# A mixed kernel of two attentions and two feed-forward layers: the first chunk of the gate projection read ahead and split by quarters, and a bias matmul on 128 rows

## What was changed

The space of the query weights (`xo_Wq`) is kept until the gate projection is over. In the cross attention's last steps, after all query projections, chunk 0 of `x1_turned` is read into it. The gate projection takes all its chunks of x from there, and the first one is worked on by quarters (one k of 128 rows of the product each). In the masked attention `trow` and `ones` have 128 partitions; GpSimd clears `trow`, and the two rows are loaded over the zeros.

```diff
-        cross_attention(nc, a, x_in, ctx_in, x1, xt_d, wg_d, big, scal, ident, neghalf)
-        quantized_ffn(nc, a, ctx_in, x1, xt_d, wg_d, x2, raw_up, raw_gate, keys_d, bias_d, big, scal, ident, neghalf)
+        first_x = top.enter_context(nc.semaphore("first_x"))
+        with ExitStack() as early:
+            wq = early.enter_context(nc.sbuf_tensor("xo_Wq", [P, 2, KD * INNER], F32R, side="right"))
+            cross_attention(nc, a, x_in, ctx_in, x1, xt_d, wg_d, wq, first_x, big, scal, ident, neghalf)
+            quantized_ffn(nc, a, ctx_in, x1, xt_d, wg_d, wq, first_x, early, x2, raw_up, raw_gate, keys_d, bias_d, big, scal, ident, neghalf)
...
+                    if s == N:
+                        sp.wait_ge(q_full, N)
+                        for i in range(2):
+                            sp.wait_ge(xt_stored[i], 16 * NB * NTE // 2)
+                        sp.dma_start(wq[:, 0, 0:KD * CT].bitcast(F32), xt_d[0]).then_inc(first_x, 16)
...
+                before.close()
...
-        if turned is not None:
-            xf = ph.sb("xf", [P, 2, KD * CT])
...
+        first_int, first_hi, first_lo = ph.sem("first_int"), ph.sem("first_hi"), ph.sem("first_lo")
...
-                    load_rows(0, 0)
+                    sp.wait_ge(first_x, 16)
+                    sp.sem_inc(xi_ready[0], 16)
...
+                def high_first():
+                    act.wait_ge(first_x, 16)
+                    act.wait_ge(xq_stored[0], 16)
+                    for k in range(KD):
+                        cols = slice(k * CT, (k + 1) * CT)
+                        ins = act.activation(xi[:, 0, cols], xf[:, 0, cols], ACT.Copy, scale=scal[:, I_X:I_X + 1])
+                        ins.then_inc(first_int, 1)
+                        act.wait_ge(first_int, k + 1)
+                        act.activation(xs[:, 0, 0, k, :], xi[:, 0, cols], ACT.Copy).then_inc(first_hi, 1)
+                    act.sem_inc(x_int, 1)
+                    act.wait_ge(first_hi, KD)
+                    act.sem_inc(x_hi, 1)
+
                 if turned is not None:
-                    high_part(0, 0, 0)
+                    high_first()
 
...
+                def low_first():
+                    for k in range(KD):
+                        dve.wait_ge(first_hi, k + 1)
+                        dve.tensor_tensor(xs[:, 0, 1, k, :], xi[:, 0, k * CT:(k + 1) * CT], xs[:, 0, 0, k, :].bitcast(F32), ALU.subtract).then_inc(first_lo, 1)
+                    dve.wait_ge(first_lo, KD)
+                    dve.sem_inc(x_lo, 1)
+
                 if turned is not None:
-                    low_part(0, 0)
+                    low_first()
...
-                    pe.wait_ge(x_lo, c + 3)
+                    if not (first and turned is not None):
+                        pe.wait_ge(x_lo, c + 3)
...
+                            if first and turned is not None and j == 0:
+                                pe.wait_ge(first_lo, k + 1)
...
-        trow = ph.sb("trow", [2, B, S], F32R)
-        ones = ph.sb("ones", [2, P], F32R)
+        trow = ph.sb("trow", [P, B, S], F32R)
+        ones = ph.sb("ones", [P, P], F32R)
...
-            sp.dma_start(trow[:].bitcast(F32), split_d.rearrange("b a s -> a b s")).then_inc(t_ready, 16)
+            sp.wait_ge(trow_cleared, 1)
+            sp.dma_start(trow[0:2].bitcast(F32), split_d.rearrange("b a s -> a b s")).then_inc(t_ready, 16)
...
+            pool.memset(trow[:].rearrange("p b s -> p (b s)").bitcast(F32), 0.0).then_inc(trow_cleared, 1)
```

More of the change, by code:

```diff
@@ L229, in jobs_of_block, with cross_attention @@
     return [("k", m) for m in range(NPAIR)] + [("v", t, h) for t in range(len(block.tiles)) for h in range(2)]
-def cross_attention(nc, a, x_in, ctx_in, x1, xt_d, wg_d, big, scal, ident, neghalf):
+def cross_attention(nc, a, x_in, ctx_in, x1, xt_d, wg_d, wq, first_x, big, scal, ident, neghalf):
     xn_d = nc.dram_tensor("xn_parts", (B, P, 2, KD, S), F32R).ap()
@@ L236, in cross_attention @@
     with Phase(nc, "xo", leaf=False) as top:
-        wq = top.sb("Wq", [P, 2, KD * INNER], F32R)
         wo = top.sb("Wo", [P, 2, NPAIR * D], F32R)
         project_context(nc, a, x_in, ctx_in, xn_d, k_d, v_d, wg_d, wq, wo, ident, neghalf)
-        attend_pairs(nc, a, x_in, xn_d, k_d, v_d, x1, xt_d, wq, wo, big, scal, ident, neghalf)
+        attend_pairs(nc, a, x_in, xn_d, k_d, v_d, x1, xt_d, wq, wo, first_x, big, scal, ident, neghalf)
 def project_context(nc, a, x_in, ctx_in, xn_d, k_d, v_d, wg_d, first, second, ident, neghalf):
@@ L585, in _, with attend_pairs @@
                         turn(n)
-def attend_pairs(nc, a, x_in, xn_d, k_d, v_d, x1, xt_d, wq, wo, big, scal, ident, neghalf):
+def attend_pairs(nc, a, x_in, xn_d, k_d, v_d, x1, xt_d, wq, wo, first_x, big, scal, ident, neghalf):
     SEG = [(0, TEXT), (TEXT, S)]
@@ L1190, in scalar_step, with quantized_ffn @@
             act.activation(self.place(par, half, m, 0), self.turned[m][:], ACT.Copy).then_inc(self.hi_done, 1)
-def quantized_ffn(nc, a, ctx_in, x1, xt_d, wg_d, x2, raw_up, raw_gate, keys_d, bias_d, big, scal, ident, neghalf):
+def quantized_ffn(nc, a, ctx_in, x1, xt_d, wg_d, wq, first_x, before, x2, raw_up, raw_gate, keys_d, bias_d, big, scal, ident, neghalf):
     xq = nc.dram_tensor("xq", (NCH, P, KD * CT), I16).ap()
@@ L1205, in quantized_ffn @@
                     wg = low.sb("wg", [P, KF, 2, KD, P], F32R)
-                    project(nc, "pg", xq, lambda part, k, j: wg[:, j, part, k, :], raw_gate, big, S_G, I_G, scal, chunk, turned=xt_d, fetch=(wg, wg_d), meanwhile=lambda ph: Meanwhile(
+                    project(nc, "pg", xq, lambda part, k, j: wg[:, j, part, k, :], raw_gate, big, S_G, I_G, scal, chunk, turned=xt_d, xf=wq[:, :, 0:KD * CT].bitcast(F32), first_x=first_x, fetch=(wg, wg_d), meanwhile=lambda ph: Meanwhile(
                         nc, ph, a["L0_ffn_w_up"], a["L0_ffn_w_down"], wu, wd_parts, ident))
+                before.close()
                 gate = gates.enter_context(nc.sbuf_tensor("qf_gate", [P, NCH * KF * CT], I16, side="right"))
@@ L1238, in scale_of, with project @@
     c.wait()
-def project(nc, name, xq, w, raw, big, scale, inverse, scal, chunk, raw_gate=None, gate=None, sq_d=None, turned=None, fetch=None, meanwhile=None):
+def project(nc, name, xq, w, raw, big, scale, inverse, scal, chunk, raw_gate=None, gate=None, sq_d=None, turned=None, xf=None, first_x=None, fetch=None, meanwhile=None):
     NBANK = 4
@@ L2025, in masked_attention @@
         r_ready, c_ready = [ph.sem(f"r_ready{i}") for i in range(NR)], [ph.sem(f"c_ready{i}") for i in range(NC)]
-        m_ready, traw_ready, t_high, t_low, t_stored, t_ready, ones_made = (
-            ph.sem(n) for n in ("m_ready", "traw_ready", "t_high", "t_low", "t_stored", "t_ready", "ones_made"))
+        m_ready, traw_ready, t_high, t_low, t_stored, t_ready, ones_made, trow_cleared = (
+            ph.sem(n) for n in ("m_ready", "traw_ready", "t_high", "t_low", "t_stored", "t_ready", "ones_made", "trow_cleared"))
         stat_done, mv_ready, var_ready, rstd_ready, shift_ready, xn_ready, spacer_d, spacer_p, spacer_a = (
```

## The computation

```python
def _L0_ffn_ref(x, w_gate, w_up, w_down):          # x: layernorm of the residual
    x = act_qdq(x)                                 # 16-bit integers, one scale for the whole tensor
    up = act_qdq(x @ lpbq_dequant(w_up).T)
    gate = act_qdq(x @ lpbq_dequant(w_gate).T)
    ...
def _L1_xattn_ref(q, k, v1, mask, W1, b1, W2, b2): # q: layernorm of the residual; k = v1 = ctx
    qp = _proj(q, W1, b1, W2, b2)
    kp = _proj(k, W1, b1, W2, b2)
    qk = jnp.einsum('bqd,bkd->bqk', qp, kp) * scale + mask
    return jnp.einsum('bqk,bkd->bqd', softmax(qk), v1)
```

## Where the time went without the edit

| what | value |
|---|---|
| time, median of 3 runs | 3376.46 us (3371.82 to 3381.22) |
| the profiled execution's own time, its span | 3377.16 us, 3375.4 us |
| TensorE busy | 3161.2 us, 94% |
| VectorE, ScalarE, GpSimd busy | 58%, 49%, 23% |
| last matmul before the gate projection ends | 1237.7 us |
| a 128x512 copy of ScalarE (L1410), reduction of VectorE (L1450) | 0.60 us, 0.69 us |
| one piece of gate weights (L1320) | 512 KB, 12 of them |
| clear of 128x2048 by GpSimd in the masked attention (L2331) | 1.815 us |
| first statistics reach GpSimd in the masked attention (L2097) | at 2325.64 us; it is free from 2320.7 |

### Its profile

The page is one execution under the profiler, slowest core; times in us unless marked ns, Lnnn a source line. Parts: engine busy times, 40 slices in busy tenths (PEclk is TensorE's granted clock), DMA queues, the critical chain, the costliest instruction groups (busy, mean ns, idle before and its releaser), DMA issues. The chain is left out here.

```text
span 3375.4 us, 51188 instructions
## 1 busy us (share of the span) xinstructions
PE 3161.2 (94%) x16792; PEld 2696.3 (80%) x16792; DVE 1962.9 (58%) x3422; ACT 1667.3 (49%) x3204; POOL 789.5 (23%) x881
## 2 busy tenths in 40 slices
PE   7999979999999969999996798997979999999998
PEld 6988969999999958887884576885857888888886
DVE  3245549999999955557888995554752222222211
ACT  3132249999999943336776785564721111111110
POOL 0000038888888830000000200003700000000000
PEclk9999989999999989999997898998989999999999
DMA  6487755555555545556666686444831110001000
GB/s 187 120 253 228 224 171 165 170 177 173 170 165 173 157 150 198 179 172 203 226 218 219 215 265 218 158 161 165 251 116 60 38 35 24 31 26 38 32 25 13
DMA packets 370165, 503.46 MB, mean 149 GB/s; under 512 B 58940, under 2 KB 237420, under 8 KB 366032
## 3 DMA queue, kind: packets, MB, share of 16 engines
q1 hardware_dynamic: 356458, 473.37, 44.6%
q0 software_dynamic: 4768, 18.88, 1.7%
q10 hardware_dynamic: 8720, 8.41, 0.7%
HBM read 292.86 MB, written 174.11 MB: 138 GB/s over the span
## 5 line engine op out<-in xcount | busy, mean ns | idle before, releaser
L2592 DVE SCALAR_TENSOR_TENSOR lf_hT<-lf_hb,lf_hT 128x512 fp32r<-128x512 f32 x128 | 88.5, 691 | 571.6 <-ACT lf_hT L2668 571.6
L2668 ACT ACTIVATE lf_hT<-lf_hb 128x512 fp32r<-128x512 f32 x128 | 76.5, 598 | 669.2 <-PE lf_py L192 639.6
L768 POOL TENSOR_TENSOR at_prob<-at_prob,at_rec 128x308 f32<-128x308 f32 (+1 forms) x256 | 261.3, 1042 | 87.6 <-DVE at_rec L808 87.3
L908 ACT ACTIVATE at_prob<-at_sc,at_nm 128x77 f32<-128x77 f32 (+1 forms) x1024 | 277.6, 385 | 7.3 <-DVE at_nm L795 4.9
L190 PE MATMUL lf_hb<-lf_xT,lf_w 128*128 128x512 f32 x512 | 204.7, 400 | 1.3 <-DVE lf_hT L2592 1.3
L192 PE MATMUL lf_hb<-lf_xT,lf_w 128*128 128x512 f32 x512 | 203.5, 398 | 0.0
L190 PE MATMUL lf_py<-lf_w,lf_hT 128*128 128x512 f32 x512 | 203.1, 397 | 0.0
L192 PE MATMUL lf_py<-lf_w,lf_hT 128*128 128x512 f32 x512 | 203.1, 397 | 0.0
L191 PE MATMUL lf_hb<-lf_xT,lf_w 128*128 128x512 f32 x512 | 203.0, 396 | 0.0
L191 PE MATMUL lf_py<-lf_w,lf_hT 128*128 128x512 f32 x512 | 202.6, 396 | 0.0
L801 DVE TENSOR_REDUCE at_sums<-at_prob 128x4 f32<-128x308 f32 (+1 forms) x256 | 166.1, 676 | 17.7 <-ACT at_prob L908 17.5
(11 more groups left out here) (334 smaller groups left out, 9229.3 us busy)
## 6 DMA issues: line engine op xcount, KB each, us to landing
at_kr<-k_rows SPq DMA_DIRECT2D x256, 128.0 KB, 2.9
at_qs<-at_qst SPq DMA_DIRECT2D x512, 64.0 KB, 2.0
raw_gate<-pg_stage SPq DMA_DIRECT2D x96, 256.0 KB, 2.0
pu_rg<-raw_gate SPq DMA_DIRECT2D x96, 256.0 KB, 3.2
raw_up<-pu_stage SPq DMA_DIRECT2D x96, 256.0 KB, 2.1
om_raw<-raw_up SPq DMA_DIRECT2D x48, 512.0 KB, 4.5
dn_raw<-raw_up SPq DMA_DIRECT2D x48, 512.0 KB, 3.8
xn_parts<-pr_xturned SPq DMA_DIRECT2D x32, 512.0 KB, 5.0
```

Of the source, the lines that this page charges most:

```text
L768: ins = pool.tensor_tensor(prob[:, i, :, lo:hi], prob[:, i, :, lo:hi], rec[:, z, g, :].unsqueeze(2).broadcast_to([P, 2 * NTE, hi - lo]), A ...
L908: ins = act.activation(prob[:, i, m, lo:hi], sc[n % 2][:, m, lo:hi], ACT.Exp, bias=nm[:, n % 2, g, m:m + 1])
L2592: dve.scalar_tensor_tensor(hT[:, i, 1, :], hb[i][:], 0.0, hT[:, i, 0, :].bitcast(F32), ALU.max, ALU.subtract).then_inc(h_done, 1)
L2668: act.activation(hT[:, m % 2, 0, :], hb[m % 2][:], ACT.Relu).then_inc(h_hi, 1)
```

## On the chip

Run time stayed within half a per cent, down by 0.37%.

| what | before | after |
|---|---|---|
| time, median of 7 runs | 3376.39 us (3371.82 to 3381.22) | 3363.89 us (3359.61 to 3366.48) |
| the profiled execution's span | 3375.4 us | 3364.4 us |
| last turning matmul of the cross attention | 1237.3 | 1234.4 |
| gate projection, first to last matmul | 1254.3 to 1528.9 (274.6 us) | 1243.5 to 1524.6 (281.1 us) |
| masked attention, first turning to last value matmul | 2328.3 to 2470.8 (142.5 us) | 2325.6 to 2459.4 (133.8 us) |

The change made the kernel 12.5 us faster: the ratio is 0.9963, with an interval of 0.9953 to 0.9973. The masked attention gives 8.7 us of it. The gate projection starts 10.8 us earlier, but its last matmul comes only 4.3 us earlier. The two profiled spans differ by 11.0 us: of the 4.3 us, 2.7 are left where the masked attention begins.

The account below looks back on a forecast made before the run. The prediction took TensorE to bound both the start of the gate projection and the masked attention. From 3376.5 us it took off 8 and 8.5 us, giving 3360 us, range 3353 to 3368.

Parts of the forecast that it names:

- The bias matmul: Masked attention: on 128 rows both steps behind it become 0.12 us; 9.3 us over 32 matmuls, or 11; counted as 8.5.
- The clear of the padded rows: Masked attention: clearing takes GpSimd about 3.6 us while it waits for the first statistics, so it costs nothing.
- The earlier start: Gate projection: first quarter ready near 1245, first piece of weights landing near 1246.3, so TensorE starts 8 us earlier.
- As the rest of the stage keeps it busy, 8 us are kept, perhaps 0.5 less: Gate projection: TensorE runs on after its start, so 8 us stay gained, perhaps 0.5 less if dequantized up-weight rows come late.
- the term that the forecast had put at 0.5: Gate projection: possible loss of 0.5 us if the dequantized rows of the up weights come late.

## Afterwards

### Why the prediction held, and which step of it failed

The forecast was 3360 us, 16.5 us faster, of which 8.5 us from the masked attention and 8 us from the gate projection. Measured were 12.5 us. The main cause of the gain is the bias matmul on 128 rows: alone it took the kernel from 3376.31 to 3367.61 us, 8.7 us. All the rest of the change alone, with the bias matmul on two rows, gave 5.9 us; of these, 2.8 us came in a kernel with nothing but the new place of the query weights. Each of these parts has an interval of about 3 us to either side, so that the sum of 8.7 and 5.9, 14.6 us, agrees with 12.5.

**The bias matmul (forecast 8.5 us, measured 8.7).** The forecast was that a matmul on 2 rows among matmuls on 128 lengthens the steps about it, and that padding it to 128 rows takes that away, less what turns into other waits. That is what the runs show; that the size agrees to 0.2 us is closer than they resolve (the interval is 4 to 10 us). The step into the matmul fell from 0.20 to 0.12 us, the two behind it from 0.31 and 0.22 to 0.12. That is 0.37 us for each of 32, 11.8 us in all (the forecast had put it at 11 with all three steps). The stage became 8.7 us shorter; behind its first matmul TensorE's waits for other engines grew from 9.6 to 11.9 us, as the forecast had allowed for. With 64 rows in place of 2 the steps stayed at 0.21, 0.31 and 0.23 us. The Trainium skill, "TensorEngine Tiling (Array Packing)", section "Tiling Modes", states that changing the tiling mode drains TensorE, and lists modes of 128, of 64 and of 32 rows. If a matmul on 64 or on 2 rows counts as such a change and one on 128 does not, the traces agree with it: 0.37 to 0.38 us for each of the first two, none for the third. That it is this drain no run here shows.

**The clear of the padded rows (forecast: costs nothing).** It took GpSimd 3.51 us of idle time. In the kernel with the bias matmul alone the masked attention's first turning matmul came 17.3 us after the last matmul of the stage before, against 17.2 before the change. In the profile of the whole change it came 18.1 us after; in two other kernels with the same clear (the late pieces of weights, and the chunk worked on in one piece) it came 17.2 us after, so the 0.9 us are not the clear's.

**The earlier start (forecast 8 us; measured 7.9 us from the end of the attention).** The forecast was that with the chunk in place, and worked on by quarters, TensorE starts when the first piece of weights lands. Counted from the last turning matmul, which ends the cross attention, the projection's first matmul came 17.0 us later before and 9.1 us later after the change. What TensorE waited for last is the landing of the first piece of weights, forecast some 1.3 us behind the first quarter and seen 1.2 us behind it.

**"As the rest of the stage keeps it busy, 8 us are kept, perhaps 0.5 less": this step failed.** The projection then took 281.1 us from its first to its last matmul, against 274.6 before: 6.5 us were lost again. I had read a stage in which TensorE never waited, and took it as one with nothing close behind TensorE. But the transfers do not start 8 us earlier. Counted from the last turning matmul, the first piece of weights is asked for after 6.0 us before the change and after 5.9 with it, and the queue has only one megabyte less to move. Ahead of the first store of results 6.3 MB of gate weights, 0.8 MB of other weights and 1.5 MB of x are asked for on the same queue, which moved 394 GB/s in the 20 us from 1244.4. So the first store landed 32.9 us after the last turning matmul before the change and 32.1 with it, although it was asked for 7.2 us sooner. Before the change it landed at 1270.16, and ScalarE needed its staging buffer again at 1270.28: there was no room. With TensorE ahead of the transfers, ScalarE waits 7.93 us for the buffer, VectorE falls behind it, and TensorE waits 3.48 us for dequantized rows of the up weights.

The 6.5 us, matmul by matmul against the profile before:

- 0.3 us in the first 4 us, where one matmul more ran at the half clock;
- 0.9 us around a first wait of 0.66 us, 8 us into the projection. There the raw up weights had landed late for VectorE, and the buffer had no part in it. This is the term that the forecast had put at 0.5;
- 5.3 us from the wait of 3.48 us on, of which 1.8 us are the matmuls at the half clock behind it (0.43 us steps in place of 0.23; the granted clock was 0.59 in the 4.2 us from 1278.2, 1.00 ahead of it and after it).

That the transfers ahead of the first stores are the cause is shown by two kernels. With four of the twelve pieces of weights asked for behind the first four stores, and the rest as in the change, the long wait was gone, the projection took 275.1 us and the kernel 3360.07 us. With the chunk read ahead but worked on in one piece, so that TensorE started 3.0 us later, the projection took 274.7 us and ended 3.3 us sooner than with quarters, counted from the end of the attention (one execution). So in this order of transfers the quarters are a loss: they bring the start forward past the point where the results can leave.

**What the forecast did not have.** The cross attention became about 3 us shorter (763.6 against 766.2 us in the profiles), though no instruction of its compute changed. Moving the query weights to the other end of the memory, with nothing else, shortened it to 761.7 us and the kernel by 2.8 us (ratio 0.9991, interval 0.9982 to 1.0). Where the granted clock was 1.00 in every kernel, the stretch from the 301st query matmul to the last took 591.4 us with the weights on the right, in five kernels, and 593.4 to 593.8 with them on the left, in three; the matmuls that read these weights took 279 to 280 ns in place of 283. The rest goes with the clock of the stage's first 64 us, 1.00 in place of 0.93. Why the matmuls are shorter is open. The shorter attention hid part of the loss in the projection: that the time came within 4 us of the forecast is in part luck.

### What to carry to other kernels

An engine that never waits in a stage can still be followed closely by transfers. When a stage is made to start earlier, look for the first buffer that has to come free again, and compare when it is needed with all the bytes that were asked for ahead of its store. Here it paid to ask for bulk loads that are needed late behind the first stores. It also paid to pad a small matmul among full ones to 128 rows, as the padding could be cleared at a time that cost nothing.

### What the runs showed of the hardware that was not expected

- A matmul on 2 or on 64 rows in a stream of matmuls on 128 rows adds 0.37 to 0.38 us over three steps, more than three times a matmul's own step of 0.12 us.
- A wait of TensorE of 3.48 us was followed by 3 us at half clock, and so cost over 5 us in all.
- A 256 KB store for which 8.6 MB of other transfers had been asked ahead, some 6 MB of it not yet landed, took 17 us from its issue to its landing; the median of the stage's 95 stores is 2.0 us.
- The same instructions of the cross attention took 761.5 to 763.6 us with one tensor at the right end of the memory and 765.7 to 766.2 us with it on the left, in eight kernels, one execution of each. At a granted clock of 1.00 the matmuls that read this tensor took 279 to 280 ns against 283, and a stretch of the stage 591.4 us against 593.4 to 593.8; the cause is open.
